# A graph network's edge loops: pieces of 256 edges of one tile, two a step, in place of pieces of 512

### Which function is being tuned?

```python
# layers 0 and 2: near node = src, far node = dst
xj = node_features[col]
m0 = s @ Wm_ss * dist + einsum('eui,ei->eu', v, r_vec) @ Wm_vv + s @ Lm_s
m1 = (s @ Wm_sv)[:, :, None] * r_vec[:, None, :] + einsum('eui,uw->ewi', v, Wm_vs) * dist + ...
agg = segment_sum(concat(m0, m1), row)
# layer 1: near = dst; w = silu(edge_attr_16 @ Wfc1) @ Wfc2, a row of 192 weights an edge
mid0 = w0 * e0 * sh0;  mid1 = w3 * einsum('eum,em->eu', e1, sh1)
mid2 = w1[:, :, None] * e0[:, :, None] * sh1[:, None, :];  mid3 = w2[:, :, None] * e1 * sh0
n0..n3 = segment_sum(mid0..mid3, edge_dst) / count
# layer 3: near = dst; products with e0, dot and cross products with e1
m_agg = segment_sum(m, dst)
# between layers: x = layernorm(x + layer(x))
```

### What does the change do?

The three edge loops take pieces of 256 edges, each of one tile, two a step. The numbers follow from the constants: 220 steps of one piece become 208 steps of two (NW = 416), in bodies of 8. Each step has two record loads, one for each half, and two PSUM banks, each with its own addition. The "conv" loop has a single set of banks (NA = 1), added up between VectorE's message operations of the next step; the other loops have two sets. An edge loop loads its schedule from DRAM at its start. The preparation makes a 256-edge plan for src in place of the 512-edge plan for dst; the collecting stage keeps its pieces of 512 edges (fine is False there) and its part of the diff is left out.

```diff
@@ -21,15 +21,16 @@
 JB = 4
 GE = JB * P
 
-NI = (E + NT * (GE - 1)) // GE
-SL = 10
-NJ = NI // SL
-assert NI % SL == 0 and EP * EC == E
+STEPS_GE = (E + NT * (GE - 1)) // GE
+SLOTS = 10
+assert STEPS_GE % SLOTS == 0 and EP * EC == E
 GF = 2 * P
 WB = GE // GF
 NW = -(-((E + NT * (GF - 1)) // GF) // WB) * WB
 NS = NW // WB
 STEPS = {GE: 2, GF: -(-NW // P)}
+SLF = 8
+assert NS % SLF == 0 and SLF % 2 == 0
 ER = (NW - E // GF) * GF // P
 TOTAL = E + ER * P
 RW = 23
...
             sp.wait_ge(pads_stored, 16 * len(net.pads) + 16)
+
+
+def load_schedule(sp, sched, row, loaded):
+
+    n = sched[2].shape[1]
+    sp.dma_start(sched[0][:, :], row[0][:, 0:n]).then_inc(loaded, 16)
+    sp.dma_start(sched[1][:, :], row[1][:, 0:n]).then_inc(loaded, 16)
...
             counts_ps = {t: net.ps(f"{t}_counts_ps", [P, 512], c) for t in keys}
             xT_ps = [net.ps(f"tab_xT_ps{s}", [S0, 4 * P], c) for s in range(2)]
             tab_ps = [net.ps(f"tab_ps{s}", [P, 512], c) for s in range(2)]
@@ -268,9 +278,8 @@
                                          s[name][:, :].rearrange("p (h o) -> p h o", o=1)).then_inc(sched_stored, 16)
                         sp.wait_ge(sched_stored, 48 * n)
                         row = [d.rearrange("(o n) -> o n", o=1) for d in s["dram"]]
-                        sp.dma_start(sched[0][:, :], row[0]).then_inc(sched_loaded, 16)
-                        sp.dma_start(sched[1][:, :], row[1]).then_inc(sched_loaded, 16)
-                        sp.dma_start(sched[2][:, :], row[2].broadcast_to([P, H * P])).then_inc(sched_loaded, 16)
+                        if sched is not None:
+                            load_schedule(sp, sched, row, sched_loaded)
 
                 for t in keys:
                     for cut in CUTS:
@@ -295,7 +304,7 @@
                     if q + 2 < NQ:
                         load_piece(q + 2)
                 schedule("dst")
-                sp.wait_ge(sched_loaded, 48 * len(scheds))
+                sp.wait_ge(sched_loaded, 48 * sum(sched is not None for _, _, sched in scheds))
                 for s in range(2):
                     sp.wait_ge(piece_stored[s], 32 * NQ // 2)
                 sp.wait_ge(row_stored, 16)
...
     MC = {"plain": C - D, "conv": C, "cross": C}[kind]
     dist, vec = {"plain": (5, 2), "conv": (2, 3), "cross": (2, 3)}[kind]
     with net.stage() as c:
+        if reload:
+            sched = (net.sb(f"{tag}_erow", [1, NW], I32, c), net.sb(f"{tag}_trow", [1, NW], I32, c),
+                     net.sb(f"{tag}_tbase", [P, NW], F32, c))
+            sched_here = net.sem(f"{tag}_sched_here", c)
+        erow, trow, tbase = sched
         recs = net.sb(f"{tag}_recs", [P, SL, JB, W], F32, c)
         far = net.sb(f"{tag}_far", [P, SL, JB], I32, c)
         rows = net.sb(f"{tag}_rows", [P, SL, JB, TW], F32, c)
@@ -924,7 +967,7 @@
         hot = net.sb(f"{tag}_hot", [P, 2, JB, P], F32, c)
         msg = net.sb(f"{tag}_msg", [P, 2, JB, MC], F32, c)
         prod = net.sb(f"{tag}_prod", [P, 3, JB, VD], F32, c)
-        agg_ps = [net.ps(f"{tag}_agg_ps{s}", [P, 512], c) for s in range(2)]
+        agg_ps = [[net.ps(f"{tag}_agg_ps{s}{w}", [P, 512], c) for w in range(W2)] for s in range(NA)]
         if kind == "cross":
             prod_act = net.sb(f"{tag}_prod_act", [P, 2, JB, VD], F32, c)
             act_prods = net.sem(f"{tag}_act_prods", c)
@@ -974,13 +1017,20 @@
 
         @block.sync
         def _(sp):
+            if reload:
+                load_schedule(sp, sched, [d.rearrange("(o n) -> o n", o=1) for d in net.steps_in_dram[reload]],
+                              sched_here)
+                sp.wait_ge(sched_here, 48)
+
             def load(j, u):
                 i = SL * j + u
                 if has(j, u, -SL):
                     sp.wait_ge(agg_done, i - SL + 1)
-                e = sp.value_load(erow[0:1, bass.ds(i, 1)], min_val=0, max_val=E)
-                sp.dma_start(recs[:, u, :, :], rec[bass.ds(e, GE), 0:W].rearrange("(p j) w -> p j w", j=JB))\
-                    .then_inc(rec_loaded[u], 16)
+                for w in range(W2):
+                    e = sp.value_load(erow[0:1, bass.ds(W2 * i + w, 1)], min_val=0, max_val=TOTAL - GW)
+                    sp.dma_start(recs[:, u, w * JW:(w + 1) * JW, :],
+                                 rec[bass.ds(e, GW), 0:W].rearrange("(p j) w -> p j w", j=JW))\
+                        .then_inc(rec_loaded[u], 16)
             steps(sp, load)
 
         @block.gpsimd
@@ -1007,7 +1057,7 @@
             AHEAD = 2
 
             def convert(j, u):
-                act.wait_ge(rec_loaded[u], 16 * j + 16)
+                act.wait_ge(rec_loaded[u], 16 * W2 * j + 16 * W2)
                 act.activation(far[:, u, :], recs[:, u, :, 1 - key], ACT.Copy).then_inc(far_ready, 1)
 
             def attributes(j, u):
@@ -1081,23 +1131,32 @@
             if kind == "conv":
                 dve.memset(msg[:, :, :, 4 * VD:C], 1.0)
             dve.wait_ge(acc_zero, 1)
-
-            def add_up(j, u):
+            if reload:
+                dve.wait_ge(sched_here, 48)
+
+            def add_up(j, u, w=0):
 
                 i = SL * j + u
-                t = dve.value_load(trow[0:1, bass.ds(i, 1)], min_val=0, max_val=NT)
-                dve.wait_ge(agg_done, i + 1)
-                if has(j, u, -1):
-                    dve.wait_ge(acc_added, i)
+                t = dve.value_load(trow[0:1, bass.ds(W2 * i + w, 1)], min_val=0, max_val=NT)
+                if w == 0:
+                    dve.wait_ge(agg_done, i + 1)
+                if w or has(j, u, -1):
+                    dve.wait_ge(acc_added, W2 * i + w)
                 to = acc[:, bass.ds(t, 1), :].rearrange("p a b -> p (a b)")[:, 0:C]
-                dve.tensor_tensor(to, to, agg_ps[u % 2][:, 0:C], ALU.add).then_inc(acc_added, 1)
+                dve.tensor_tensor(to, to, agg_ps[u % NA][w][:, 0:C], ALU.add).then_inc(acc_added, 1)
 
             def relate(j, u):
 
                 i = SL * j + u
-                dve.wait_ge(rec_loaded[u], 16 * j + 16)
-                dve.tensor_scalar(rel[:, u % 2, :], recs[:, u, :, key], tbase[:, bass.ds(i, 1)], None, ALU.subtract)\
-                    .then_inc(rel_ready, 1)
+                dve.wait_ge(rec_loaded[u], 16 * W2 * j + 16 * W2)
+                if W2 == 1:
+                    dve.tensor_scalar(rel[:, u % 2, :], recs[:, u, :, key], tbase[:, bass.ds(i, 1)], None,
+                                      ALU.subtract).then_inc(rel_ready, 1)
+                else:
+                    dve.tensor_tensor(rel[:, u % 2, :].rearrange("p (w j) -> p w j", w=W2),
+                                      recs[:, u, :, key].rearrange("p (w j) -> p w j", w=W2),
+                                      tbase[:, bass.ds(W2 * i, W2)].unsqueeze(2).broadcast_to([P, W2, JW]),
+                                      ALU.subtract).then_inc(rel_ready, 1)
 
             def body(j, u):
                 i, m = SL * j + u, u % 2
@@ -1161,24 +1220,31 @@
                     o3 = out[:, :, VD:4 * VD].rearrange("p j (k f) -> p j k f", k=3)
                     dve.tensor_tensor(o3[:, :, :, S0:VD], wv[:, :, 2 * S0:2 * S0 + V0].unsqueeze(2).broadcast_to([P, JB, 3, V0]),
                                       sc[:, :, S0:D].rearrange("p j (f k) -> p j k f", k=3), ALU.mult)
+                    if NA == 1 and has(j, u, -1):
+                        add_up(j + (u - 1) // SL, (u - 1) % SL, 0)
                     dve.wait_ge(prod_ready, 3 * i + 2)
                     dve.tensor_tensor(out[:, :, S0:VD], wv[:, :, 2 * S0 + V0:TW], dot[:, :, :], ALU.mult)\
                         .then_inc(prod_ready, 1)
+                    if NA == 1 and has(j, u, -1):
+                        add_up(j + (u - 1) // SL, (u - 1) % SL, 1)
                     dve.tensor_tensor(o3[:, :, :, 0:S0], w0f[:, :, :].unsqueeze(2).broadcast_to([P, JB, 3, S0]),
                                       e3.unsqueeze(3).broadcast_to([P, JB, 3, S0]), ALU.mult).then_inc(dve_msgs, 1)
+                if W2 > 1 and NA > 1 and has(j, u, -1):
+                    add_up(j + (u - 1) // SL, (u - 1) % SL)
                 if has(j, u, 1):
                     relate(j + (u + 1) // SL, (u + 1) % SL)
-                if has(j, u, -1):
-                    add_up(j + (u - 1) // SL, (u - 1) % SL)
+                if NA > 1 and has(j, u, -1):
+                    add_up(j + (u - 1) // SL, (u - 1) % SL, W2 - 1)
             steps(dve, body)
-            add_up(NJ - 1, SL - 1)
+            for w in range(W2):
+                add_up(NJ - 1, SL - 1, w)
 
         @block.tensor
         def _(pe):
             def attributes(j, u):
 
                 i = SL * j + u
-                pe.wait_ge(rec_loaded[u], 16 * j + 16)
+                pe.wait_ge(rec_loaded[u], 16 * W2 * j + 16 * W2)
                 if has(j, u, -1):
                     pe.wait_ge(recT_ready, i)
                 pe.transpose(recT_ps[:, :], recs[:, u, :, :].rearrange("p j w -> p (j w)"), net.ident[:, :])\
@@ -1220,24 +1286,24 @@
```

(45 more changed lines are left out.)

52 lines of the change are left out of this document (35 added, 17 removed).

### What did one profiled run look like?

How to read it: one execution, slowest core, us unless ns; L and a number is a source line. 1 busy time by engine, 2 the same in 40 slices (tenths; PEclk the granted TensorE clock), 3 DMA queues, 4 the chain that set the end, 5 groups by cost and what they waited for, 6 DMA issues and landing times. The chain is left out here.

```text
span 6865.6 us, 107950 instructions
## 1 busy us (share of the span) xinstructions
PE 5189.3 (76%) x23276; PEld 3131.3 (46%) x23277; DVE 4797.9 (70%) x10938; ACT 2237.5 (33%) x7578; POOL 3531.7 (51%) x3482
## 2 busy tenths in 40 slices
PE   5177777769899888888877777777699956666666
PEld 4033333359555455555555555555455533333335
DVE  9677777757677789999954555555467777777773
ACT  2132222200011133333323222222111156666663
POOL 0077777720000077777733777777200067777771
PEclk9998888889899899999976989889799988888886
DMA  2344454479333233333352333333633323333344
GB/s 59 95 143 135 136 138 136 134 231 298 127 111 106 77 84 87 87 87 87 87 56 58 77 76 77 77 76 76 83 110 110 109 70 80 81 80 80 81 76 60
DMA packets 680303, 693.36 MB, mean 101 GB/s; under 512 B 343397, under 2 KB 589907, under 8 KB 680047
## 3 DMA queue, kind: packets, MB, share of 16 engines
q0 software_dynamic: 166656, 344.94, 20.2%
q1 hardware_dynamic: 427094, 286.00, 14.6%
q10 hardware_dynamic: 86438, 61.09, 3.8%
HBM read 555.46 MB, written 113.95 MB: 98 GB/s over the span
## 5 line engine op out<-in xcount | busy, mean ns | idle before, releaser
L1000 POOL DMA_INDIRECT e_rows<-table,e_far x2640 | 2685.9, 1017 | 2635.1 <-ACT e_far L1011 1865.3
L1239 PE MATMUL e_agg_ps<-e_msg,e_hot 128*128 128x385 f32 (+1 forms) x3520 | 1424.2, 554 | 535.9 <-ACT e_msg L1048 362.3
L1239 PEld LDWEIGHTS e_agg_ps<-e_msg,e_hot 128*128 128x128 f32 x3520 | 719.1, 215 | 1146.3 <-issue 865.3
L765 POOL DMA_INDIRECT made<-sp_made,sp_place x832 | 844.2, 1015 | 567.0 <-DVE sp_made L736 322.0
L625 PE MATMUL sp_row_ps<-tab,sp_hotT 128*128 x1664 | 776.5, 621 | 340.7 <-DVE sp_hotT L708 340.4
L1233 PE MATMUL e_agg_ps<-e_msg,e_hot 128*128 128x288 f32 x1760 | 674.4, 469 | 179.8 <-DVE e_msg L1126 179.7
L625 PEld LDWEIGHTS sp_row_ps<-tab,sp_hotT 128*128 128x128 f32 x1664 | 348.9, 218 | 767.7 <-issue 767.7
L1043 ACT ACTIVATE e_msg<-e_rows,e_recs 128x160 f32<-128x160 f32 x880 | 304.7, 416 | 862.3 <-DMA e_rows<-table,e_far 862.3
L1228 PE MATMUL e_agg_ps<-e_rows,e_hot 128*128 128x160 f32 x1760 | 442.9, 337 | 144.2 <-DMA e_rows<-table,e_far 127.7
L1045 ACT ACTIVATE e_scaled<-e_rows,e_recs 128x160 f32<-128x160 f32 x880 | 304.6, 416 | 689.4 <-DMA e_rows<-table,e_far 689.4
L1228 PEld LDWEIGHTS e_agg_ps<-e_rows,e_hot 128*128 128x128 f32 x1760 | 369.3, 217 | 316.6 <-issue 181.1
(11 more groups left out here) (346 smaller groups left out, 8275.2 us busy)
## 6 DMA issues: line engine op xcount, KB each, us to landing
e_recs<-made SPq DMA_DIRECT2D x220, 400.0 KB
n_xrep<-n_flat SPq DMA_DIRECT2D x520, 128.0 KB
sp_keyb<-dst_row ACTq DMA_DIRECT2D x416, 128.0 KB
e_rows<-table,e_far POOLq DMA_INDIRECT x2640
n_arep<-n_flat SPq DMA_DIRECT2D x260, 128.0 KB
e_recs<-rec_dst SPq DMA_DIRECT2D x440, 46.0 KB
made<-sp_made,sp_place POOLq DMA_INDIRECT x832
sp_recs<-rec_dst SPq DMA_DIRECT2D x416, 23.0 KB
```

Source lines behind the costliest of these rows:

```text
L765: pool.indirect_dma_start(made, bass.IndirectOffsetOnAxis(ap=place[:, u, q:q + 1], axis=0), to[:, u % SO, q, :], None).then_inc(stored[u % ...
L1000: pool.indirect_dma_start(rows[:, u, q, :], None, table[0:NT * P, :], bass.IndirectOffsetOnAxis(ap=far[:, u, q:q + 1], axis=0))\
L1239: last = pe.matmul(agg_ps[m][:, 0:C], hot[:, m, q, :], msg[:, m, q, 0:C], start=(q == 0), stop=(q == JB - 1))
```

### How fast was the old version?

| | |
|---|---|
| median of 3 runs | 6866.24 us (6855.89 to 6880.7) |
| profiled execution's own time | 6867.42 us |
| span in the profile | 6865.6 us, granted clock 0.895 |
| TensorE matmul busy | 5189.3 us (76%) |
| VectorE busy | 4797.9 us (70%), 10938 instructions |
| ScalarE busy | 2237.5 us (33%) |
| GpSimd busy | 3531.7 us (51%), 3482 instructions |
| stretch 2500 to 3400 us (e1) | PE 802.07, DVE 823.46, ACT 354.40, POOL 678.83 busy of 900 |
| stretch 3850 to 4600 us (e2) | PE 560.88, DVE 405.11, ACT 210.34, POOL 577.58 busy of 750 |
| stretch 5600 to 6500 us (e3) | PE 578.86, DVE 663.00, ACT 603.54, POOL 699.80 busy of 900 |

### What was predicted before the run?

The prediction took GpSimd's issue of gathers to bound the second and third loop, and VectorE to become the first loop's limit. Sum: 6866 - 64 - 66 - 21 + 10 = 6725 us, range 6685 to 6785.

### Faster or slower?

The kernel now needs 2.6% less time.

The changed kernel takes 6683.74 us (median of 4 runs, 6675.23 to 6695.7) against 6863.57 us for the kernel before on the same chip: a ratio of 0.9736, 95% interval 0.9712 to 0.976. The sum hides three different outcomes.

What follows compares the result with a forecast made beforehand.

Steps and rivals of the forecast that it cites:

- direction: Whole kernel: the change makes it faster, chance 0.94; within 0.3% 0.03, slower 0.03.
- the counted steps: Second and third loop: 220 steps become 208, 12 x 5.31 = 64 and 12 x 5.48 = 66 us saved.
- a second addition of 0.55 to 0.62 us: Second and third loop: it fits into VectorE's waits of 2.4 and 1.2 us, so GpSimd keeps the pace.
- the time of a gather: Gathering loops: GpSimd's pace per gather read from the trace, 1.265, 1.327 and 1.369 us.
- The first loop: VectorE becomes the limit at about 5.25 us a step: 1092 against 1113 us, 21 saved.
- the second addition, taken as 0.55 us: First loop: an addition takes 0.551 us, while VectorE has only 0.36 us a step to spare.
- the forecast pace of GpSimd: First loop: GpSimd's gathers at 1.265 us each, 5.06 us a step.
- The single set of banks: Costs little: TensorE can't begin the next sums before the step's last message, and both additions come before that.
- Lockstep: First loop, slower case: sums finish just as the first addition wants them, 6 us a step, +135 us; slower 0.03.
- gathers 4% slower: Other loops, same slower case: two record loads a step slow gathers, +90 us, whole 6961 us; slower 0.03.
- 10 us for loading schedules: Start of each loop: schedule load of an estimated 3 us, three times; preparation plans change a few us either way.

### Why was the prediction right in direction and too small?

**The direction and the counted steps.** The prediction said that GpSimd's gathers set the pace of all three gathering loops and that 220 steps becoming 208 saves 64 and 66 us in the second (plain) and third (cross) loop. At the old pace, 48 fewer gathers are worth just that: 48 x 1.337 = 64 and 48 x 1.385 = 66 us. That a second addition of 0.55 to 0.62 us fits into VectorE's waits there was right too: VectorE still waits for gathered rows in both.

**The main cause of what it missed.** It held the time of a gather fixed. That step failed. A gather takes 945 ns, but in the plain loop about 1290 ns when it starts while VectorE compares a constant row of numbers, the ramp, with the nodes' numbers to make the one-hot matrix, an operation with both inputs in SBUF; the pace of 1.327 us a gather that was read from the trace was 945 ns gathers with such hold-ups mixed in. The second addition moved the comparison away from the gathers' starts, the mean gather fell from 1022 to 963 ns and from 1065 to 1030, and 55 and 37 us came on top of the counted steps: 119 and 104 us saved, where 64 and 66 were forecast. The shorter gathers make up most of the addition: 59 and 35 ns on 832 gathers are 49 and 29 us; the rest was not taken apart. Under the comparison, gathers of more than 1000 ns fell from 175 to 54 in the plain loop and from 131 to 40 in the cross loop. In the cross loop those under the sums and differences of products rose from 73 to 145, so its gain is a balance of both. Two runs show the hold-up as the cause. In the kernel before, with only the ramp moved to PSUM in these two loops, the mean gather of the plain loop was 947 ns, the two loops took 62 and 65 us less and the whole was 1.6% faster (0.9844). With only a second, useless addition in those two loops of the kernel before, 512-edge pieces kept, the mean was 964 ns and the whole 1.1% faster (0.9888).
**The first loop.** The prediction had VectorE become its limit at 5.25 us a step and 21 us saved. It did become the limit, but at 5.52 us in the median, and the loop grew by 28 us (1141.5 to 1169.3). The mis-sized term is the second addition, taken as 0.55 us. The prediction left 5.06 - 0.36 = 4.70 us for VectorE's other work, so the addition with its reads cost 5.52 - 4.70 = 0.82 us. In a step of the kernel after, around the two additions:

```profile
2902.49 0.67 DVE L1221 TENSOR_TENSOR e_msg<-e_w_ps,e_scaled 128x384 f32<-128x384 f32 x1
...
2903.30 0.56 DVE L1146 TENSOR_TENSOR acc<-acc,e_agg_ps 128x385 f32 x1
...
2903.77 0.28 DVE L1226 TENSOR_TENSOR e_msg<-e_w_ps,e_dot 128x128 f32<-128x128 f32 x1
...
2904.27 0.56 DVE L1146 TENSOR_TENSOR acc<-acc,e_agg_ps 128x385 f32 x1 [0.21 <-issue]
...
2904.74 0.95 DVE L1230 TENSOR_TENSOR e_msg<-e_w0f,e_recs 128x768 f32<-128x768 f32 x1
```

Each addition first reads its tile number into a register. Before the change the one read stood behind the step's longest product (0.95 us) and the short subtraction after it, and did not show: VectorE was idle for 0.0 us ahead of 158 additions. Now the reads stand behind operations of 0.67 and 0.28 us, and the addition starts 0.14 us after the first has ended and 0.22 us after the second. With the reads left out (all additions to one tile) the loop took 1131.0 us, 38 less; with both reads put behind the comparison VectorE idled 0.79 us a step there and the loop took 1253.5 us. What remains without the reads above the 208 x 5.06 = 1053 us that the forecast pace of GpSimd would give, 78 us, is for the most part the hold-up again: the mean gather was then 1040 ns, against 954 before the change, which is 72 us on 832 gathers. Before the change this loop's gathers had mostly missed VectorE's two-SBUF-input operations (16 long ones among 633), and after it they met them (116 among 572). With this loop alone put back to 512-edge pieces it took 1138.0 us. Whether taking away the hold-ups alone would help this loop while the reads stand was not run.

**The rest.** The single set of banks cost little, as said: VectorE's wait for TensorE's sums was 10.5 us in 800. Lockstep between TensorE's sums and the additions at 6 us a step, and gathers 4% slower by the second record load, the way to a slower kernel that the prediction named, did not come: undisturbed gathers took 945 ns before and 947 ns after. The prediction put down 10 us for loading schedules, an estimated 3 us each, and the changed preparation. In the plain loop 4.6 us passed from the first of the schedule's loads to the first record load; the stretches between the loops grew by 7.1 and 6.2 us, the first gather came 8.6 us sooner, and 3.9 us were added behind the last. The whole, -64 - 66 - 21 + 10 = -141 us, should have read -119 - 104 + 28 and about +9 for the rest: -186 us between the two profiled executions. That the forecast of the whole missed by only 41 us is in part luck: 92 us of unforeseen gain in two loops stand against 49 us that the first loop fell short.

### What carries over to other kernels?

When GpSimd's gathers set the pace, look at the spread of their durations and not at the mean: a median of 946 with a mean of 1022 ns says that some are held up, and the order of time says under which VectorE operation. Giving such an operation one input in PSUM took its hold-ups away at no cost to the operation (684 ns against 689), which beats relying on where it happens to fall; an unrelated change may shift that phase either way. Price a VectorE operation whose address comes from a register with the read that feeds it, and put a single read behind the longest operation at hand: two in a row left 0.79 us idle.

### What was not expected of the hardware?

- The hold-up is one-sided in these traces: a gather that started under the comparison took up to 1457 ns in the plain loop before, while the comparisons kept a mean of 684 to 689 ns in the plain and the cross loop of every kernel. Gathers held under the comparison ended 0.82 us after it, the median in every trace.
- The order decides: in the kernel before, 652 gathers started while VectorE did nothing and saw a comparison or a product of rows and records start within 0.9 us, and none of them took more than 957 ns.
- Additional VectorE work, an addition of 0.62 us a step in one loop and 0.55 us in another, shortened the kernel by 1.1%.
- Reading two numbers from SBUF into VectorE's registers left VectorE idle for 0.79 us a step where they followed a 0.69 us operation. How the cost splits between the read and its passage through the instruction queue was not measured.
- What fixes the phase between the gathers and VectorE's operations stays open: the runs show only that it moved with each change of VectorE's order.
